# Softmax sums in 32 rows of a strip, and another order of all engines

## What was changed

Each sum over keys is computed into 32 rows of its strip of 32 rather than into one, the reciprocal covers all 128 rows, and each copy reads the 32 rows of its strip, each for four destination partitions. The copies move the same 64.0 KB each. Besides, PERIOD and all tables of times are replaced, which gives each engine another order; the steps themselves stay.

```diff
-PERIOD = 177.157
+PERIOD = 178.583
...
-    f_return=[139.604, 607.876, 168.735, 627.087],
-    f_divide=[172.771, 613.43, 175.646, 630.919],
+    f_return=[136.505, 609.278, 167.842, 632.396],
+    f_divide=[174.557, 615.222, 177.073, 637.658],
...
-    o_gather=[423.171, 502.166],
-    o_recip=[425.303, 505.071],
+    o_gather=[424.756, 506.852],
+    o_recip=[427.888, 510.299],
...
-    store=[685.987],
+    store=[698.654],
...
-        f_rz = sb("f_rz", [97, 2, C])
+        f_rz = sb("f_rz", [C, 2, C])
...
                 for j in range(4):
                     part = slice(h * HALF + j * C, h * HALF + (j + 1) * C)
-                    row = f_rz[32 * j:32 * j + 1, h, :].rearrange("a (x n) -> a x n", x=1)
-                    sp.dma_start(fsum[:, part], row.broadcast_to([1, C, C])).then_inc(f.row[h], 16)
+                    rows = f_rz[32 * j:32 * (j + 1), h, :].rearrange("r (x n) -> r x n", x=1)
+                    sp.dma_start(fsum[:, part], rows.broadcast_to([32, 4, C])).then_inc(f.row[h], 16)
...
-                dve.reciprocal(f_rz[:, h, :], P_CHAIN[0:97, 0:C]).then_inc(sem.chain, 1)
+                dve.reciprocal(f_rz[:, h, :], P_CHAIN[:, 0:C]).then_inc(sem.chain, 1)
...
-                    last = mm(P_CHAIN[32 * j:32 * j + 1, 0:C], f32(ones_r[:, 0:1]), fsum[:, part])
+                    last = mm(P_CHAIN[32 * j:32 * (j + 1), 0:C], f32(ones_r[:, 0:32]), fsum[:, part])
```

More of the change, by code:

```diff
@@ L167 @@
[L167 to L183 removed]
+    g_stat=[4.452],
+    g_average=[17.619],
+    g_var=[18.015],
+    g_apply=[21.049],
@@ new lines @@
+    s_out=[366.698, 424.114, 463.694, 506.21],
+    o_gather=[424.756, 506.852],
+    o_recip=[427.888, 510.299],
+    o_return=[428.718, 511.129],
+    o_move=[464.336, 507.532],
+    o_spread=[514.891, 516.325],
+    o_divide=[515.488, 517.22],
+    o_project=[520.676, 525.582],
+    o_residual=[522.312, 526.886],
+    i_stat=[528.683],
+    i_apply=[531.97],
+    f_out=[638.974],
+    t_project=[642.87, 645.166, 647.558],
+    t_tokens=[644.37, 646.429, 648.82],
+    t_norms=[650.515],
+    t_keys=[654.813],
@@ L185 @@
+    t_matrix=[672.509],
+    t_keep=[674.747],
+    t_ksum=[675.128],
+    t_scale=[676.322],
+    t_turn=[679.455, 681.927],
+    t_turned=[680.8, 684.306],
+    t_out=[686.001, 696.826],
+    t_leave=[687.307, 698.007],
+    store=[698.654],
+    g_root=[18.887],
+    p_root=[183.057],
+    i_root=[530.456],
+    t_root=[651.87],
+    g_scale=[20.08],
+    p_scale=[185.843],
+    i_scale=[531.609])
 CHAIN_READER = dict(g_average="g_var", p_average="p_var", f_qk="f_hi", p_qk="p_hi",
@@ new lines @@
+    dict(load=[9.22],
+         g_stat=[13.66],
+         g_average=[16.14],
+         g_var=[16.84],
+         g_apply=[19.38],
+         f_qk=[32.57, 533.22, 36.43, 535.98, 47.57, 541.96, 51.44, 545.82],
+         f_hi=[33.75, 534.4, 37.61, 537.16, 48.75, 543.14, 52.62, 547],
+         f_lo=[35.16, 535.8, 39.02, 538.57, 50.16, 544.54, 54.02, 548.41],
+         f_value=[54.78, 548.54, 57.18, 550.9],
+         f_keep=[56, 549.76, 58.53, 552.12],
+         f_vlo=[57.22, 550.98, 59.75, 553.34],
+         f_max=[82.3, 549.43, 86.55, 551.79, 90.47, 553.86, 94.4, 555.92, 98.32, 558.11, 101.07, 560.49,
+         103.14, 564.52, 105.2, 566.91],
+         f_max_read=[83.09, 550.22, 87.33, 552.58, 91.26, 554.65, 95.19, 556.71, 99.54, 559.22, 101.86,
+         561.34, 103.93, 565.63, 105.99, 567.69],
+         f_shift=[96.49, 558.21, 107.84, 570.08],
+         f_base=[97.58, 560.19, 125.68, 571.71],
+         f_based=[98.18, 560.75, 126.36, 572.97],
+         f_scores=[56.61, 549.77, 101.41, 563.29, 104.17, 565.18, 107.97, 569.67, 110.47, 571.82, 116.91,
+         575.95, 120.56, 577.98, 122.83, 584.29, 125.11, 588.86, 132.57, 593.23, 135.08, 599.89, 140.87,
+         604.46, 143.27, 609.65, 147.41, 611.53, 149.69, 616, 153.83, 619.81],
+         f_less=[98.95, 562.47, 102.99, 564.31, 107.12, 568.83, 108.99, 570.69, 111.74, 574.8, 117.93,
+         577.25, 121.81, 581.28, 123.86, 585.31, 128.09, 590.2, 134.35, 596.72, 138.49, 602.8, 142.12,
+         605.61, 144.42, 610.79, 148.56, 614.58, 153.1, 617.14, 154.94, 620.83],
+         f_exp=[100.48, 563.19, 104.14, 565.16, 107.9, 569.54, 109.87, 571.51, 114.35, 576.46, 118.64,
+         579.76, 122.52, 584.21, 124.62, 591.84, 128.8, 598.39, 135.88, 599.44, 139.2, 605.2, 143.78,
+         610.16, 147.92, 612.02, 150.2, 616.51, 154.31, 621.59, 158.55, 627.35],
+         f_plo=[101.76, 564.47, 106.61, 568.84, 110.36, 572.31, 112.84, 574.78, 116.81, 578.93, 121.11,
+         582.22, 124.99, 586.9, 127.46, 594.31, 130.09, 599.68, 138.34, 602.15, 141.66, 609.16, 146.24,
+         612.62, 150.39, 615.09, 152.86, 618.97, 156.77, 624.05, 161.01, 629.81],
+         f_add=[9.22, 9.22, 105.37, 566.38, 109.13, 571.07, 111.6, 573.55, 115.57, 577.69, 119.87,
+         580.99, 123.75, 585.67, 126.22, 593.07, 9.22, 9.22, 137.11, 600.91, 140.43, 606.68, 145.01,
+         611.38, 149.15, 613.86, 151.62, 617.73, 155.53, 622.82, 159.77, 628.58],
+         f_pv=[103.48, 565.88, 108.54, 570.24, 113.26, 575.38, 114.9, 578.55, 121.13, 582.39, 123.41,
+         590.76, 127.18, 597.31, 133.14, 597.88, 137.68, 603.76, 142.7, 609.07, 146.84, 610.81, 149.12,
+         615.42, 153.23, 620.38, 157.36, 626.27, 158.11, 626.84, 162.43, 632.26],
+         f_move=[134.29, 600.48, 163.45, 633.3],
+         f_sums=[132.34, 607.77, 162.2, 630.43],
+         f_recip=[133.59, 608.33, 163.45, 631.45],
+         f_return=[134.49, 609.23, 164.35, 632.35],
+         f_divide=[171.57, 615.17, 177.13, 637.61],
+         p_stat=[179.64],
+         p_average=[181.7],
+         p_var=[182.45],
+         p_apply=[199.91],
+         p_qk=[201.2, 204.38, 208.41, 210.91],
+         p_hi=[202.38, 205.62, 209.59, 213.1],
+         p_lo=[203.79, 207.02, 211, 214.69],
+         p_value=[230.75, 232.99],
+         p_keep=[231.97, 234.21],
+         stack=[218.76, 320.46],
+         m_max=[268.43, 272.58, 274.42, 278.38, 280.21, 282.31, 284.87, 286.7, 289.09, 291.49, 294,
[5 rows of a table added]
+         m_max_read=[268.98, 273.14, 275.04, 278.93, 281.03, 282.96, 285.42, 287.71, 289.77, 292.16,
[5 rows of a table added]
+         m_both=[306.51, 343.18, 398.17, 442.84],
+         m_turn=[307.15, 350.67, 399.07, 443.47],
+         m_neg=[308.14, 352.79, 400.39, 444.54],
+         m_row=[308.47, 353.11, 400.71, 444.87],
+         s_scores=[323.57, 327.35, 330.08, 332.35, 334.63, 339.04, 341.48, 345.93, 348.24, 350, 351.8,
[5 rows of a table added]
+         s_exp=[325.12, 328.07, 330.76, 333.04, 336.35, 339.72, 344.86, 346.49, 348.92, 350.56, 352.41,
[5 rows of a table added]
+         s_pv=[335.2, 343.7, 344.58, 348.81, 352.24, 356.42, 361.74, 365.19, 368.97, 378.01, 383.02,
+         389.43, 394.96, 401.67, 408.18, 422.97, 428.54, 435.19, 439.58, 446.03, 450.19, 451.85, 457.41,
+         461.57, 470.74, 471.19, 477.37, 483.49, 489.87, 491.48, 497.2, 504.96],
+         s_out=[366.65, 424.06, 463.64, 506.16],
+         o_gather=[424.7, 506.8],
+         o_recip=[427.84, 510.25],
+         o_return=[428.67, 511.08],
+         o_move=[464.28, 507.48],
+         o_spread=[514.84, 516.28],
+         o_divide=[515.44, 517.17],
+         o_project=[520.63, 525.53],
+         o_residual=[522.26, 526.84],
+         i_stat=[528.63],
+         i_apply=[531.92],
+         f_out=[638.93],
+         t_project=[642.82, 645.12, 647.51],
+         t_tokens=[644.32, 646.38, 648.77],
+         t_norms=[650.47],
+         t_keys=[654.76],
+         t_matrix=[672.46],
+         t_keep=[674.7],
+         t_ksum=[675.08],
+         t_scale=[676.27],
+         t_turn=[679.41, 681.88],
+         t_turned=[680.75, 684.26],
+         t_out=[685.95, 696.78],
+         t_leave=[687.26, 697.96],
+         store=[698.61],
+         g_root=[17.5],
+         p_root=[183.11],
+         i_root=[530.41],
+         t_root=[651.82],
+         g_scale=[18.47],
+         p_scale=[185.9],
+         i_scale=[531.56],),
@@ new lines @@
+    dict(load=[0.06],
+         g_stat=[4.5],
+         g_average=[21.54],
+         g_var=[21.93],
+         g_apply=[24.97],
+         f_qk=[45.72, 533.22, 48.49, 535.98, 56.65, 541.96, 59.65, 545.83],
+         f_hi=[46.9, 534.4, 49.8, 537.16, 57.83, 543.14, 61.21, 547.01],
+         f_lo=[48.66, 535.8, 52.37, 538.57, 59.23, 544.55, 62.69, 548.41],
+         f_value=[63.12, 548.54, 65.48, 550.9],
+         f_keep=[64.34, 549.76, 66.86, 552.12],
+         f_vlo=[65.56, 550.99, 69.28, 553.35],
+         f_max=[70.99, 549.43, 77.29, 551.79, 79.36, 553.86, 83.28, 555.92, 85.62, 558.11, 87.69, 560.5,
+         91.78, 564.52, 97.73, 566.91],
+         f_max_read=[71.9, 550.22, 78.08, 552.58, 80.15, 554.65, 84.35, 556.71, 86.41, 559.22, 88.51,
+         561.34, 92.7, 565.63, 98.52, 567.7],
+         f_shift=[85.65, 558.21, 100.82, 570.08],
+         f_base=[86.75, 560.2, 124.34, 571.72],
+         f_based=[87.55, 560.75, 125.51, 572.97],
```

(264 more changed lines are left out.)

1093 lines of the change are left out of this document (343 added, 750 removed), and 328 rows, old and new, of tables (m_max, m_max_read, s_exp, s_scores).

## What the kernel has to compute

```python
attn = jax.nn.softmax(jnp.einsum('bnd,bmd->bnm', q, k) * scale, axis=-1)
out = jnp.einsum('bnm,bmd->bnd', attn, v)
```

## The kernel as it stood

| | before |
|---|---|
| median of 3 runs | 6817.65 us (6817.07 to 6818.79) |
| the profiled execution, its span | 6827.93 us, 6825.8 us |
| TensorE matmul busy | 5862.3 us (86%) |
| VectorE busy | 4732.5 us (69%) |
| ScalarE busy | 4123.2 us (60%) |
| GpSimd busy | 3447.9 us (51%) |
| copies fsum<-f_rz | 512 of 64.0 KB, median 6.3 us from issue to landing |

### Its profile

The page is one execution under the profiler, slowest core; times in us unless marked ns, Lnnn a source line. Parts: engine busy times, 40 slices in busy tenths (PEclk is TensorE's granted clock), DMA queues, the critical chain, the costliest instruction groups (busy, mean ns, idle before and its releaser), DMA issues. The chain is left out here.

```text
span 6825.8 us, 83467 instructions
## 1 busy us (share of the span) xinstructions
PE 5862.3 (86%) x29330; PEld 2806.0 (41%) x29330; DVE 4732.5 (69%) x5813; ACT 4123.2 (60%) x5700; POOL 3447.9 (51%) x2742
## 2 busy tenths in 40 slices
PE   5788888898888888888888888888888888888885
PEld 2344444444444444444444444443444444444433
DVE  3677677677767777767777777777677777777662
ACT  2565566665566666566665566665566666566652
POOL 4354455554555554555554555554555554555433
PEclk7999999999999999999999999999999999999997
DMA  1121221211221212211222211222221222211210
GB/s 35 17 28 23 34 29 19 33 31 24 34 29 19 33 31 24 34 26 22 32 32 24 34 26 22 32 32 24 31 28 23 32 32 25 32 27 23 30 19 11
DMA packets 150720, 186.92 MB, mean 27 GB/s; under 512 B 45472, under 2 KB 113312, under 8 KB 150304
## 3 DMA queue, kind: packets, MB, share of 16 engines
q1 hardware_dynamic: 150304, 181.60, 19.8%
HBM read 17.93 MB, written 16.78 MB: 5 GB/s over the span
## 5 line engine op out<-in xcount | busy, mean ns | idle before, releaser
L1854 DVE TENSOR_REDUCE mx_half<-p_max 128x2 f32<-128x1024 f32 x2048 | 2498.7, 1220 | 612.1 <-PE p_max L2054 605.4
L1717 ACT ACTIVATE p<-p_head 128x1024 f32<-128x1024 f32 x2048 | 2092.4, 1022 | 1372.9 <-PE p_head L2054 1107.2
L1581 POOL TENSOR_TENSOR fsum<-fsum,fp 128x512 f32<-128x512 f32 x768 | 986.0, 1284 | 1275.2 <-ACT fp L1694 1274.9
L1560 POOL TENSOR_TENSOR fp_lo<-fp,fp_hi 128x512 fp32r<-128x512 f32 x1024 | 1320.1, 1291 | 360.8 <-ACT fp L1694 360.8
L2054 PE MATMUL p_max<-ks,qs 63*128 63x512 f32 x4096 | 1052.1, 510 | 515.7 <-DVE mx_half L1854 342.2
L1692 ACT ACTIVATE fp_hi<-fp 128x512 fp32r<-128x512 f32 x1024 | 644.8, 630 | 860.6 <-DVE fp L1908 635.1
L2054 PE MATMUL p_acc<-p,v 128*17 128x512 f32 x8192 | 1126.1, 628 | 0.1
L2054 PEld LDWEIGHTS p_max<-ks,qs 63*128 63x128 f32 x4096 | 401.1, 192 | 1534.1 <-DVE mx_half L1854 1086.7
L2054 PE MATMUL p_head<-qs,ks 64*128 64x512 f32 x4096 | 948.8, 459 | 32.8 <-ACT p L1717 8.8
L1694 ACT ACTIVATE fp<-fp 128x512 f32<-128x512 f32 x1024 | 631.8, 617 | 0.0
L2054 PEld LDWEIGHTS p_head<-qs,ks 64*128 64x128 f32 x4096 | 410.8, 197 | 517.1 <-ACT p L1717 360.8
(11 more groups left out here) (185 smaller groups left out, 8584.0 us busy)
## 6 DMA issues: line engine op xcount, KB each, us to landing
fsum<-f_rz SPq DMA_DIRECT2D x512, 64.0 KB, 6.3
qs<-cq_hi SPq DMA_DIRECT2D x128, 256.0 KB, 4.9
ks<-ck_hi SPq DMA_DIRECT2D x128, 256.0 KB, 5.0
x_in<-x_dram SPq DMA_DIRECT2D x32, 512.0 KB, 3.5
qs<-cq_lo SPq DMA_DIRECT2D x64, 256.0 KB, 5.4
ks<-ck_lo SPq DMA_DIRECT2D x64, 256.0 KB, 5.0
out_dram<-x SPq DMA_DIRECT2D x32, 512.0 KB, 2.7
o<-o SPq DMA_DIRECT2D x256, 32.0 KB, 1.9
```

Source lines behind the costliest of these rows:

```text
L1560: pool.tensor_tensor(fp_lo[u % 2][:, :], fp[u % 2][:, :], f32(fp_hi[u % 2][:, :]), ALU.subtract).then_inc(f.plo, 1)
L1581: pool.tensor_tensor(dst, dst, fp[u % 2][:, :], ALU.add).then_inc(f.sum, 1)
L1717: act.activation(p1[slot][:, 2 * pr:2 * pr + 2, :], P_HEAD[:, :].rearrange("p (e n) -> p e n", e=2), ACT.Exp, scale=float(DH) ** -0.5).the ...
L1854: dve.reduce_max(mx_half[:, pr, :, t, kh], P_MAX[:, :].rearrange("p (e n) -> p e n", e=2), AX.X)\
```

## Timing with the edit

New time over old: 0.8918, so faster.

The changed kernel takes 6081.07 us (4 runs, 6076.69 to 6081.39) beside 6818.14 us of the kernel before in the same comparison: a ratio of 0.8918, 95% interval 0.8902 to 0.8933.

The account below looks back on a forecast made before the run. It took VectorE's waits for the reciprocal copies as on the path: some 450 us removed, 40% counted as 180 us, less 46 and 12.7 for period and ending, leaving about 120 us. Forecast 6700 us, range 6590 to 6835.

Parts of the forecast that it names:

- 40% of the removed waits: Share of some 450 us of removed VectorE waits that the prediction counted as time of the path: 180 us.
- its own rows: Profile rows of the kernel before: at one late multiply VectorE had idled 3.41 us, TensorE's weight load 4.08, ScalarE 3.16.
- 320 us by faster copies: VectorE's waits for the reciprocal copies: 3.3 us less for each of 98 waits, about 320 us in all.
- 130 and 40 us by later places: Steps placed further behind their transfers: about 130 us less waiting for reciprocal copies, about 40 for the heads' sums.
- the 450 it went on with: The prediction's total of VectorE waits removed by faster copies and later places: some 450 us.
- the 59 us that it took off for a longer period and ending: Cost of the new tables: period 1.43 longer, 46 us over 32 images, and the last image ending 12.7 later.
- 8.5 us of copying: Copying of the reciprocals before a waiting multiply, expected to become about 5.2 us with 32 source partitions.
- its case: One set of four copies: issues begin at 6369.15, the multiply that needs them starts at 6379.61 after 3.41 us idle.
- the DMA engines' 61%: Busy share of the 16 DMA engines while copies run, read as all of them reading one partition at a time.
- The waits for the sums of the heads: VectorE's waits for the heads' sums, 205.1 us; places 1.0 and 1.2 us later were to give back about 40.
- 170 us of waits: The new order's share of removed VectorE waits: about 130 us for reciprocal copies and about 40 for heads' sums.
- the rival named in the forecast: Copies land no sooner, new places only move idleness, longer period and ending stay: about 6875 us; slower given 0.17.

## Review

### Why the prediction was wrong

The change made the kernel 737 us faster, not 118, because the copies of the reciprocals into all partitions had been slow by their source, a single row each, and the waits for them were paid in full. With the new copies alone, under the old order, the kernel took 6071.7 us; with the new order alone 6785.9 us; before it took 6817.65 us.

- **Direction and place: right.** The forecast named VectorE's waits for these copies (515.8 us, 98 times) as the wait on the path. They fell to 12.3 us, and the kernel became faster.
- **The weight of a wait: the step that failed.** The forecast took 40% of the removed waits as time of the path, without a reason for the 40%. With only the copies changed, 664 us of waits for transfers went and the span lost 747 us: 1.1 us for each. With only one of the four sets of copies made slow again, 199 us of waits cost 217 us. Two things together make that weight. All engines keep to an order, so TensorE stands while VectorE does: TensorE was idle for 547 us less, and its waits for VectorE fell by 545 us. That alone is 0.8 us for each. And after such a stand TensorE works on at the lower clock for a while: the mean granted clock rose from 0.931 to 0.980, and TensorE's busy time for the same matmuls fell by 200 us, which takes the weight past one. The forecast had seen both engines idle in its own rows, and had no term for the clock. Its removed waits (320 us by faster copies, 130 and 40 us by later places) also add up to 490 us and not to the 450 it went on with, which at 40% is a matter of 16 us. At 1.1 us for each, its 450 us, less the 59 us that it took off for a longer period and ending, would have given about 440 us; most of the rest is that 700 us of waits went and not 450.
- **How much sooner the copies land: too small.** The forecast let 8.5 us of copying (in its case the last of four copies, from issue to landing) become 5.2 us, by filling the DMA engines' 61% to the full. The median copy went from 6.3 to 2.2 us, and while copies ran the engines' share fell to 20%: their busy time had been packets held up, 171 ns for one of 512 B before and 37 ns after. Reading a single partition was only part of the cause. When the four copies read single rows of partitions 0, 36, 72 and 108, each landed in 4.1 us and the kernel took 6190 us; with 0, 33, 66 and 99 it was 6.2 us and 6788 us. So copies that read single rows 32 partitions apart had been in each other's way. By the Trainium skill, page "SBUF — State Buffer", section on the DMA port swizzle, partitions 0 and 32 share a port, and so do 64 and 96; the runs agree, though no pair was tried by itself.
- **The waits for the sums of the heads: credited to the wrong part.** The forecast took 40 of these 205.1 us off for later places in the order (by the tables shown the step stands 1.0 and 0.5 us further behind its gather, not 1.0 and 1.2). With only the copies changed these waits fell to 29.8 us, and with a single slow set ahead of them, for which VectorE itself hardly waits, they came back to 207.3 us, and the kernel took 6314 us. Slow transfers cost what is queued behind them.
- **The new places: counted as a gain, and they were none.** The forecast credited the order with 170 us of waits, at 40%. Alone, the new order took 263 us of waits for transfers away and 222 us came back as VectorE's waits for TensorE's maxima; 30 us of time were gained, 0.1 us for each and not 0.4. Moving a step behind its transfer took the wait away here, and not the lateness of what depends on it. That half of the rival named in the forecast (idleness that only moves elsewhere) was right for the order. With fast copies the new order came out 15 us slower than the old (6084.4 and 6069.2 us, and the intervals of their ratios overlap a little), where the forecast had priced its longer period and ending at 59.

Left open: why the new order alone keeps so low a clock (0.928) with a third fewer waits for transfers, so that TensorE was busy 71 us longer while it stood 94 us less; which of its stalls remain was not tried apart. And copies of one row each land in 4.1 us even from partitions 0, 36, 72 and 108, against 2.5 us for copies of 16 rows; whether the single partition or its port is the limit there was not tried.

### What to carry to other kernels

Look at the source of a broadcast copy as at its destination: spread it over at least 16 partitions, in a form whose slowest dimension keeps all 16 DMA engines at work (16 rows 6078 us, 8 rows 6228 us, 2 rows 7106 us), and choose the rows of copies that run together so that they do not get in each other's way (0, 36, 72 and 108 rather than 0, 32, 64 and 96). Where engines run in a fixed order, count a wait of VectorE that stops TensorE at its full length or a little more (1.1 us for each here), as the clock can be lower after it, and count what is queued behind the slow transfer. Make the transfer faster before moving the work that waits for it: here the move alone turned one wait into another.

### What the runs showed of the hardware that was not expected

- Single-row copies of the same bytes, packets and engines landed in 6.2 us from partitions 0, 33, 66 and 99 and in 4.1 us from 0, 36, 72 and 108; that is 598 us of the kernel's time.
- A DMA packet of 512 B took 171 ns in the mean while copies read single rows 32 partitions apart, 107 ns with rows 36 apart, and 37 ns when each copy read 32 rows.
- A copy that reads 2 rows was slower than one that reads a single row (7106 and 6786 us), since by its packets it ran on 2 DMA engines and not on 16.
- A queue with slow transfers ahead makes SyncE's issues themselves longer: 1.95 and 2.87 us against 0.61 and 0.59 us for the same transfers.
- A reciprocal of 128 x 128 takes 946 ns, that of 97 x 128 took 948 ns: the 31 rows more are free.
